# Graph attention with residual and layer normalization on one NeuronCore: the previous block's normalization steps placed one to two quarters later in the engines' order

## The chip, the cores and the metric

The kernel runs on 1 core of one Trainium2 chip. The metric is the device time of that core in microseconds (us). Five engines work side by side, each on its own list of instructions in order, and meet only through semaphores: TensorE (PE, with its weight loads shown as PEld), VectorE (DVE), ScalarE (ACT), GpSimd (POOL) and SyncE (SP), which here only issues DMA transfers.

## The reference

A graph attention layer over 4096 nodes with 256 features and 4 heads of 64, then a residual and a layer normalization:

```python
Wh = (H @ W).reshape(n, 4, 64)
sl = einsum('nhd,hd->nh', Wh, a_l); sr = einsum('nhd,hd->nh', Wh, a_r)
e = leaky_relu(sl[:, :, None] + sr.T[None, :, :], 0.2)
e = where(mask[:, None, :], e, -inf)          # mask = adj + eye > 0
out = einsum('nhm,mhd->nhd', softmax(e, axis=2), Wh).reshape(n, 256)
x = layernorm(x + elu(out), eps=1e-5)
```

## The kernel before, in words

The exponential of a leaky ReLU is one of two products of a factor of the row and a factor of the column, and which of the two applies is the sign of sl + sr. So the kernel makes no 4096 x 4096 exponential. It keeps, for each head, sign bits and mask bits as fp8 weights, and lets TensorE sum precomputed column parts (`parts`) under them.

**Tiling.** The 4096 rows are handled in 8 blocks of 512 (`NB`), each block in 4 units, one for each head (`H`), each unit in 4 quarters of 1024 columns (`NQ`). A quarter is called here by its step within the block, 0 to 15, which is `NQ * h + k`. "Quarter 3" is the last of head 0, "quarter 7" the last of head 1, and so on. The first block (0), blocks 1 to 6 and the last block (7) are separate code; blocks 1 to 6 are one hardware loop (`Fori`) on each engine.

**One quarter.** The sign of sl + sr is taken in eight pieces of 128x512. ScalarE takes the first five or six (`compare`, lines 459 to 473, activations on L468; the table `SHARE` says how many), VectorE the rest (L623). VectorE then joins signs and mask (`signs`, L637), which waits for ScalarE's pieces of the same quarter (`cmp_act`), and splits off the positive half (`positive`, L643). TensorE does 64 matmuls (L382), the first 32 once `signs` is done, the other 32 once `positive` is done, and then counts `quarter_done` up. There are four buffers for signs and bits, so ScalarE's `compare` of quarter g waits only for VectorE's `signs` of quarter g - 4.

**Order on VectorE in a step g.** `signs(g)`, its pieces of quarter g + 1, `positive(g)`; in each fourth step (3, 7, 11, 15) the sums of the head before (`add_sums`, L656 to L659); in even steps the conversion of one 512x512 piece of the next block's adjacency to bytes (`to_bytes`, L600). Then, where the constants of line 49 say so, a part of the epilogue of the block before.

**Order on ScalarE in a step g.** Its pieces of quarter g (`compare`); in steps 2, 6, 10 and 14 four scaled copies of the head before out of PSUM (`scale_d`, L483) stand between the last four pieces, and the first of them waits until TensorE has finished the last quarter of that head (step 6 waits for quarter 3, step 10 for quarter 7). Then a part of the epilogue, where line 49 says so.

**The epilogue of the block before** runs within the next block, so that it lies beside that block's quarters:

- `divide` on VectorE (L667 to L673), at `AT_DIVIDE`: the attention output y1.
- `exponential` on ScalarE (L492), at `AT_EXP`: exp(y1) for the ELU; waits for `divide`.
- `add_residual` and `moments` on VectorE (L682 to L700), at `AT_FINISH`: ELU, residual, mean and variance; waits for `exponential`. GpSimd then takes the inverse root (L333).
- `shifts` on VectorE (L704), at `AT_SHIFTS`: waits for the inverse root.
- `normalize` on ScalarE (L498), at `AT_NORM`: waits for `shifts`.
- `store` on ScalarE's DMA queue (L504), at `AT_STORE`.

```python
for k in range(NQ):                                                # ScalarE, unit
    compare(c, h, k, sums_of(c, h, k, K_SCALE, LATE_SCALE))
    if epilogue and NQ * h + k == AT_EXP:
        exponential(c - 1, c - 1)
    if epilogue and NQ * h + k == AT_NORM:
        normalize(c - 1)
```

**SyncE's queue** (`during`, from line 262) is written out by hand. It issues adjacency loads (L211), transposes of the byte pieces into the mask (L220), and loads of the sl rows (L227). In its midst it waits for `sum_done` (the end of `add_residual`) to reload the residual input `xin` (L231); the adjacency load of piece 5 and the transpose of piece 3 of the next block stand behind that wait.

After block 7 a tail does the last epilogue with nothing beside it (lines 573 to 579 and 847 to 853); it doesn't use the constants of line 49.

Of the kernel before, what the change touches and what calls it, by code (L numbers as in the profile page):

```python
# [18 lines left out]
def graph_attention(nc, x, adj, w, a_l, a_r, sl_rows, out):  # L19
# [26 lines left out]
    LATE_SCALE = {(2, 1): (0, 0), (3, 0): (0, 1), (3, 3): (0, 2)}  # L46
    LATE_ADD = {(2, 2): (0, 0), (3, 1): (0, 1), (3, 3): (0, 2)}

    AT_DIVIDE, AT_EXP, AT_FINISH, AT_SHIFTS, AT_NORM, AT_STORE = 3, 4, 4, 5, 7, 7
    POOL_HEADS = 3  # L50
    ALL, FIRST, LAST = (0, H), (0, H - 1), (H - 1, H)
    BIT = 0x20
# [826 lines left out]
```

How the kernel before makes its waits and increments, by code:

```python
            def load_adj(c, q):  # L202
                if isinstance(c, int):
                    src = adj[c * BLK:(c + 1) * BLK, q * BLK:(q + 1) * BLK]
                else:
                    src = adj.rearrange("(c r) m -> c r m", r=BLK)[c, :, q * BLK:(q + 1) * BLK]
                if not isinstance(c, int) or NB * c + q >= 2:
                    sp.wait_ge(bytes_ready, NB * c + (q - 1))
                rows_of = src.rearrange("(g p r) m -> g p r m", g=2, r=2)
                for g in range(2):
                    sp.dma_start(adj_in[:, q % 2, 2 * g:2 * g + 2], rows_of[g]).then_inc(adj_loaded[q % 2], 16)
# [1 line left out]
            def turn_mask(c, q):  # L213
                sp.wait_ge(bytes_ready, NB * c + (q + 1))
                sp.sem_inc(mask_free, 1)
                by = adj_by[:, q % 2, :].bitcast(U16).rearrange("p (g m) -> p g m", g=2)
                to = mask[:, c & 1, q, :].bitcast(U16).rearrange("p (b g n) -> p b g n", b=SUB, g=2)
                for g in range(2):
                    sp.dma_start_transpose(to[:, :, g, :], by[:, g, :]).then_inc(mask_landed[q % 2], 16)
# [1 line left out]
            def load_sl(c, h):  # L222
                if not isinstance(c, int) or c >= 1:
                    sp.wait_ge(cmp_act, 4 * H * (c - 1) + (4 * h + 4))
                    sp.wait_ge(cmp_dve, 4 * H * (c - 1) + (4 * h + 4))
                src = sl_rows.rearrange("h (c n) -> c h n", n=BLK)[c, h:h + 1, :]
                sp.dma_start(slb[:, h, :], src.to_broadcast([P, BLK])).then_inc(sl_loaded[h], 16)
```

## Time and profile before

| what | value |
|---|---|
| time, median of 3 runs | 654.44 us (653.19 to 656.05) |
| profiled execution, its own time | 655.04 us |
| its span, first to last instruction | 653.3 us |
| busy: PE / DVE / ACT / POOL | 82% / 87% / 84% / 12% of the span |
| mean granted TensorE clock | 0.934 |
| mean rate of the HBM traffic over the span | 136 GB/s |

No engine is busy all the time, and three are busy for more than 80% of it. The table alone does not say which of them sets the pace; that is read from who waits for whom, and from the timeline of one block. A start in the timeline is in us from the start of the span. On VectorE and ScalarE an instruction is shown to its last write, and the next one starts some 0.1 us before that, so the length of a stretch is read from start to start and not from the sum of durations.

### The profile page before, as it was taken

To read this page: it belongs to the slowest core of one execution; us is meant where nothing else is said; L and a number is where in the kernel's file an instruction comes from. 1 tells how busy PE (TensorE), PEld (TensorE's weight loads), DVE (VectorE), ACT (ScalarE), POOL (GpSimd) and SP (SyncE) were. 2 spreads that over 40 slices of the span, in tenths; PEclk is the share of its full clock that TensorE was granted. 3 is DMA by queue.
4 is the path that set the end of the run, shared out by engine and by line. 5 is a ranking of instruction groups with operands and counts; after the bars stand their busy time and mean duration, and the time that the engine had idled before them with its cause. 6 is when DMAs were issued, how large, how long until landed. Compare 5 with 4: busy or idle time off the path is not lost.

```text
span 653.3 us, 21092 instructions
## 1 busy us (share of the span) xinstructions
PE 538.6 (82%) x8419; PEld 523.1 (80%) x8419; DVE 566.3 (87%) x974; ACT 547.0 (84%) x992; POOL 76.7 (12%) x60
## 2 busy tenths in 40 slices
PE   3957334799979979997999799988999799996991
PEld 3745234799979979987999799988999799996991
DVE  3457799788798999989998999899989998989984
ACT  1455799687889997999799979997999799989962
POOL 2545588100000000000000000000000000001000
PEclk9978858799999989999899989998999899998996
DMA  7999622548488989898989877998799869621000
GB/s 258 203 325 251 187 44 58 157 124 221 100 219 193 179 156 219 181 177 170 203 204 193 167 196 209 188 182 183 179 194 218 168 167 199 128 38 42 27 2 32
DMA packets 122440, 106.82 MB, mean 164 GB/s; under 512 B 72656, under 2 KB 85456, under 8 KB 122352
## 3 DMA queue, kind: packets, MB, share of 16 engines
q1 hardware_dynamic: 118128, 101.28, 69.3%
q10 hardware_dynamic: 4224, 4.19, 2.0%
q8 instruction: 76, 1.25, 0.8%
q14 instruction: 12, 0.10, 0.0%
HBM read 84.41 MB, written 4.26 MB: 136 GB/s over the span
## 4 chain that ended last, share of the span: by engine, by line
issue 83%; DVE 6%; PE 4%; DMA 2%; SPq 2%; POOL 2%; ACT 1%; POOLq 0%; DVEq 0%
DVE store_parts L793 3%; PE acc L421 3%; POOL store_parts L349 1%; DMA bits<-in_x 1%; SPq L220 1%; PE tb L395 1%; DVE adj_by L600 1%; DMA mask<-adj_by 1%; DVE bits L637 1%; DVE wmax L744 1%; SPq L211 1%; ACT y L498 0%; DVE mask L726 0%; ACT y L526 0%; POOL rstd L333 0%
## 5 line engine op out<-in xcount | busy, mean ns | idle before, releaser
L382 PE MATMUL acc<-store_parts,bits 128*128 128x130 f16 x8192 | 490.4, 225 | 71.0 <-issue 31.4
L382 PEld LDWEIGHTS acc<-store_parts,bits 128*128 128x128 fp8e4 x8192 | 484.6, 100 | 76.7 <-issue 76.7
L468 ACT ACTIVATE sgn<-slb,slr 128x512 int8<-128x512 f32 x674 | 427.9, 720 | 4.7 <-ACT y L498 4.7
L637 DVE SCALAR_TENSOR_TENSOR bits<-sgn,mask 128x1024 uint32<-128x1024 uint32 x128 | 157.0, 1226 | 31.5 <-ACT sgn L468 19.8
L623 DVE TENSOR_SCALAR sgn<-slb,nsr 128x512 uint8<-128x512 f32 x286 | 123.4, 481 | 0.0
L600 DVE TENSOR_SCALAR adj_by<-adj_in 128x2048 uint8<-128x2048 int32 x64 | 81.2, 1268 | 11.4 <-DMA mask<-adj_by 9.9
L643 DVE TENSOR_SCALAR bits<-bits 128x1024 uint32<-128x1024 uint32 x128 | 90.2, 704 | 0.3
L333 POOL TENSOR_TENSOR rstd<-var,half 128x4 f32<-128x4 f32 x8 | 9.7, 1212 | 520.8 <-DVE var L700 520.8
L483 ACT ACTIVATE scratch<-acc,cn 128x130 f32<-128x130 f32 x128 | 46.0, 362 | 18.7 <-PE acc L382 15.4
L454 ACT ACTIVATE sgn<-slb,slr 128x512 int8<-128x512 f32 x64 | 40.5, 707 | 0.0
L492 ACT ACTIVATE y<-y 128x1024 f32<-128x1024 f32 (+2 forms) x9 | 8.7, 962 | 33.5 <-DVE y L673 33.5
L421 PE MATMUL acc<-wext,mask 128*128 128x264 f32 x128 | 32.4, 410 | 0.5 <-ACT y L526 0.5
L340 POOL TENSOR_TENSOR store_parts<-y,near 128x1024 f32<-128x1024 f32 x14 | 28.3, 2043 | 37.0 <-ACT near L529 37.0
L526 ACT COPY y<-acc 128x1024 f32<-128x1024 f32 x8 | 8.1, 1014 | 26.7 <-DVE slr L734 26.7
L421 PEld LDWEIGHTS acc<-wext,mask 128*128 128x128 f32 x128 | 25.8, 207 | 5.2 <-issue 0.8
L793 DVE SCALAR_TENSOR_TENSOR store_parts<-store_parts,far 128x260 f16<-128x260 f32 x56 | 26.4, 543 | 1.3 <-POOL store_parts L349 1.3
L349 POOL TENSOR_SCALAR store_parts<-store_parts,far 128x260 f16<-128x260 f32 x20 | 25.8, 1308 | 9.9 <-DVE store_parts L793 5.2
L498 ACT ACTIVATE y<-y,shift,rstd 128x256 f32<-128x256 f32 x32 | 16.6, 597 | 4.4 <-DVE shift L704 4.4
L395 PE MATMUL tb<-ident,bits 128*128 128x128 f32 x64 | 11.8, 346 | 10.1 <-DMA bits<-in_x 9.2
L656 DVE TENSOR_TENSOR scratch<-acc,scratch 128x390 f32<-128x390 f32 x32 | 17.8, 558 | 1.9 <-ACT scratch L483 1.9
L395 PEld LDWEIGHTS tb<-ident,bits 128*128 128x128 f32 x64 | 10.2, 182 | 10.7 <-issue 10.4
L548 ACT ACTIVATE store_parts<-store_parts,far 128x260 f16<-128x260 f32 x36 | 15.3, 505 | 1.5 <-DVE far L784 1.3
(66 smaller groups left out, 150.4 us busy)
## 6 DMA issues: line engine op xcount, KB each, us to landing
adj_in<-in_adj SPq DMA_DIRECT2D x128, 512.0 KB, 5.0
slb<-sl_rows SPq DMA_DIRECT2D x32, 256.0 KB, 4.6
bits<-in_x SPq DMA_DIRECT2D x8, 512.0 KB, 6.6
xin<-in_x SPq DMA_DIRECT2D x8, 512.0 KB, 4.0
out<-y ACTq DMA_DIRECT2D x8, 512.0 KB, 3.3
mask<-adj_by SPq DMA_TRANSPOSE x128, 5.2
wext<-in_L_gnn_W SPq DMA_DIRECT2D x1, 256.0 KB, 2.8
mask<-in_L_gnn_a_l SPq DMA_DIRECT2D x1, 128.0 KB, 3.5
```

The costliest lines, as they stand in the source:

```text
L349: last = nc.gpsimd.tensor_scalar(parts[:, q, :, h, 1, 0:DK1], products(q)[:, 1, :, h, :], far[:, 1, q, h:h + 1], None, ALU.mult)
L382: last = nc.tensor.matmul(acc[:, bank, col:col + PW], by[i][:, q, b, s, :], parts[:, QB * k + q, b, h, i, :], start=first, stop=final, ski ...
L395: last = nc.tensor.transpose(tb[:, kk, s * P:(s + 1) * P], x_slot(q)[:, s, kk * P:(kk + 1) * P], ident[:])
L421: last = nc.tensor.matmul(acc[:, s, 0:WX], xt[:, q % 2, kk, s * P:(s + 1) * P], wext[:, kk, :], start=kk == 0, stop=kk == KT - 1)
L454: last = nc.scalar.activation(to[:, q % QB, b, :], slb[:, h, :], ACT.Sign, bias=slr[:, q, b, H + h:H + h + 1])
L468: last = nc.scalar.activation(to[:, q, b, :], slb[:, h, :], ACT.Sign, bias=slr[:, QB * k + q, b, H + h:H + h + 1])
L483: ins = nc.scalar.activation(td[:, s, :], acc[:, bank, col:col + PW], ACT.Copy, scale=cn[:, c, s, h:h + 1])
L600: nc.vector.tensor_scalar(adj_by[:, q % 2, :].rearrange("p (g m r) -> p g r m", g=2, r=2), adj_in[:, q % 2].rearrange("p (g r) m -> p g r ...
L623: last = nc.vector.tensor_scalar(to[:, q, b, :], slb[:, h, :], nsr[:, QB * k + q, b, h:h + 1], 255.0, ALU.is_le, ALU.mult)
L637: nc.vector.scalar_tensor_tensor(out=pairs[k][1], in0=sgn[:, k, :], scalar=FLIP, in1=m, op0=ALU.bitwise_xor, op1=ALU.bitwise_and).then_inc ...
L643: nc.vector.tensor_scalar(pairs[k][0], pairs[k][1], FLIP, 2, ALU.bitwise_and, ALU.logical_shift_right).then_inc(pair_ready, 1)
L793: last = nc.vector.scalar_tensor_tensor(out=parts[:, q, :, h, i, DK1:PW], in0=products(q)[:, i, :, h, :], scalar=far[:, i, q, h:h + 1], in ...
```

## The change

Five constants of the order change; the work is the same. `exponential` goes from the end of step 4 to the end of step 5, `add_residual` and `moments` from 4 to 6, `shifts` from 5 to 8, `normalize` from 7 to 9 and `store` from 7 to 9. `divide` stays at 3. They hold for blocks 1 to 7, seven epilogues; the tail is not touched.

```diff
-    AT_DIVIDE, AT_EXP, AT_FINISH, AT_SHIFTS, AT_NORM, AT_STORE = 3, 4, 4, 5, 7, 7
+    AT_DIVIDE, AT_EXP, AT_FINISH, AT_SHIFTS, AT_NORM, AT_STORE = 3, 5, 6, 8, 9, 9
```

## Rows read from the trace of the kernel before

**Rows 1.** Who waited for whom, whole span: us, times, longest; then GpSimd's group.

```profile
ACT y L492 <- DVE y L673: 33.5, 9, 4.9
...
DVE bits L637 <- ACT sgn L468: 19.8, 19, 3.1
...
L333 POOL TENSOR_TENSOR rstd<-var,half 128x4 f32<-128x4 f32 x8 | 9.7, 1212 | 520.8 <-DVE var L700 520.8
```

**Rows 2.** Timeline of VectorE, steps 4 to 10 of block 2: start, us, instruction, idle before.

```profile
252.27 1.22 DVE L637 SCALAR_TENSOR_TENSOR bits<-sgn,mask 128x1024 uint32<-128x1024 uint32 x1
...
255.94 1.22 DVE L682 SCALAR_TENSOR_TENSOR y<-y,xin 128x1024 f32<-128x1024 f32 x1
...
260.77 1.23 DVE L637 SCALAR_TENSOR_TENSOR bits<-sgn,mask 128x1024 uint32<-128x1024 uint32 x1 [0.18 <-issue]
...
263.31 0.15 DVE L704 SCALAR_TENSOR_TENSOR shift<-mv,rstd 128x4 f32<-128x4 f32 x1
263.38 1.22 DVE L637 SCALAR_TENSOR_TENSOR bits<-sgn,mask 128x1024 uint32<-128x1024 uint32 x1
...
267.44 1.22 DVE L637 SCALAR_TENSOR_TENSOR bits<-sgn,mask 128x1024 uint32<-128x1024 uint32 x1
...
271.52 1.23 DVE L637 SCALAR_TENSOR_TENSOR bits<-sgn,mask 128x1024 uint32<-128x1024 uint32 x1 [0.33 <-ACT sgn L468]
...
275.20 1.23 DVE L637 SCALAR_TENSOR_TENSOR bits<-sgn,mask 128x1024 uint32<-128x1024 uint32 x1
...
279.64 1.23 DVE L637 SCALAR_TENSOR_TENSOR bits<-sgn,mask 128x1024 uint32<-128x1024 uint32 x1 [1.82 <-ACT sgn L468]
```

**Rows 3.** Timeline of ScalarE over the same steps.

```profile
252.47 1.06 ACT L492 ACTIVATE y<-y 128x1024 f32<-128x1024 f32 x1 [3.98 <-DVE y L673]
...
258.94 0.35 ACT L483 ACTIVATE scratch<-acc,cn 128x130 f32<-128x130 f32 x1
...
261.79 3.17 ACT L468 ACTIVATE sgn<-slb,slr 128x512 int8<-128x512 f32 x5
264.85 2.08 ACT L498 ACTIVATE y<-y,shift,rstd 128x256 f32<-128x256 f32 x4
...
267.62 9.30 ACT L468 ACTIVATE sgn<-slb,slr 128x512 int8<-128x512 f32 x15 [0.69 <-ACT y L498]
276.83 0.34 ACT L483 ACTIVATE scratch<-acc,cn 128x130 f32<-128x130 f32 x1
```

**Rows 4.** The exponential in the timeline of blocks 1, 3 and 4.

```profile
184.80 1.06 ACT L492 ACTIVATE y<-y 128x1024 f32<-128x1024 f32 x1 [3.20 <-DVE y L673]
...
320.08 1.06 ACT L492 ACTIVATE y<-y 128x1024 f32<-128x1024 f32 x1 [3.95 <-DVE y L673]
...
387.67 1.06 ACT L492 ACTIVATE y<-y 128x1024 f32<-128x1024 f32 x1 [3.96 <-DVE y L673]
```

**Rows 5.** Timeline of TensorE: runs of matmuls without a gap, and the gap before each.

```profile
194.47 5.70 PE L382 MATMUL acc<-store_parts,bits 128*128 128x130 f16 x69 [4.60 <-DVE bits L637]
...
281.01 3.79 PE L382 MATMUL acc<-store_parts,bits 128*128 128x130 f16 x64 [0.57 <-DVE bits L637]
...
308.27 21.07 PE L382 MATMUL acc<-store_parts,bits 128*128 128x130 f16 x320 [4.24 <-issue]
...
376.33 19.54 PE L382 MATMUL acc<-store_parts,bits 128*128 128x130 f16 x320 [4.70 <-issue]
```

**Rows 6.** Windows: length, busy time of PE, PEld, DVE, ACT, POOL, PEclk, DMA share, GB/s.

```profile
308.27:314.10 5.83, 5.83 (x55) 5.83 (x56) 5.83 (x10) 5.83 (x11) 0.00 (x0) 0.50 0.79 209
376.33:379.00 2.67, 2.67 (x26) 2.67 (x27) 2.67 (x6) 2.67 (x6) 0.00 (x0) 0.50 0.75 224
```

**Rows 7.** Timeline of TensorE in the last block, from its quarter 4 on.

```profile
590.29 3.79 PE L382 MATMUL acc<-store_parts,bits 128*128 128x130 f16 x64 [1.41 <-DVE bits L637]
...
597.91 41.44 PE L382 MATMUL acc<-store_parts,bits 128*128 128x130 f16 x704 [3.83 <-DVE bits L637]
```

**Rows 8.** The page's DMA issues: number and us to landing.

```profile
mask<-adj_by SPq DMA_TRANSPOSE x128, 5.2
```

## The prediction

> **What bounds the kernel now.** I read the waits of the whole span first, since three engines are over 80% busy and busy time alone can't rank them. ScalarE's longest wait is the exponential's for `divide`, 33.5 us in 9 times, and VectorE waited 19.8 us for ScalarE's sign pieces [rows 1]. So two engines wait for each other in turn. The timeline of block 2 shows where. I count in us from the start of `signs` of step 4 (252.27), called t = 0 in each block. VectorE starts steps 5, 6, 7, 8, 9 and 10 at 8.50, 11.11, 15.17, 19.25, 22.93 and 27.37, and it idles only 0.33 before step 8 and 1.82 before step 10, both for ScalarE [rows 2]. ScalarE idles 3.98 until the exponential at 0.20 and then never waits for another engine up to step 10 [rows 3]. So ScalarE comes too early to step 4, waits there, pays the normalization (264.85 to 267.62, 2.77 us with the wait of the store) and is late at steps 8 and 10. That costs 2.15 us a block. The other blocks repeat it: from exponential to exponential 67.6 us [rows 3, 4]. All else in a loop block is VectorE's own work: 67.6 - 2.15 = 65.4 us. TensorE has gaps, but a special one: at each turn of the hardware loop it idles 4.2 to 5.0 us (two shown, 4.24 and 4.70) and then runs at the granted clock of 0.50, 1.2 GHz, for 2.7 to 5.8 us [rows 5, 6]. In the last block it runs without a gap from quarter 5 to its end [rows 7], so there TensorE sets the pace.
>
> **The parts, with their prices.** *What is removed.* With the exponential after step 5, ScalarE does that step's six pieces in the idle time. A piece is 9.21 / 15 = 0.614 us [rows 3], six are 3.68, so it is ready at -3.78 + 3.68 = -0.1, and y1 at 0.20: 3.98 us of waiting become 0.3. That makes ScalarE 3.7 us early and takes away VectorE's two waits: a gain of 2.15 us a block, if nothing takes their place.
>
> *What VectorE's order becomes.* Without the residual (255.94 to 260.77, 4.83 us) step 4 lasts 3.67. Step 5 lasts 2.54, step 6 4.06, step 7 3.75 (271.52 - 0.33 - 267.44), step 8 3.68, step 9 2.62 [rows 2]. The residual now follows step 6 and the shift (0.07 in the queue) step 8. The same instructions run, so VectorE's own sum stays 65.4.
>
> *New wait at step 10 (certain by the order).* The shift is the last thing of VectorE's step 8, so it comes out when step 9 begins. ScalarE takes the normalization after its pieces of step 9, which it has long done (below), so it waits for the shift, starts about 0.13 after VectorE's step 9, needs 2.77, and only then does its step 10, six pieces with the four scaled copies among them: 4.65 us, from 267.62 + 12 x 0.614 = 274.99 to 279.64 [rows 2, 3]. VectorE can start step 10 at 0.13 + 2.77 + 4.65 = 7.55 after step 9, not 2.62: it stands 4.93 us. Before, two steps lay between shift and normalization (263.31 and 264.85, no wait); now only one does, and the heaviest step of ScalarE stands right behind it.
>
> *New wait at step 6.* The exponential ends at 1.16; three pieces (1.84) more, and ScalarE wants its first scaled copy at 3.0. This copy needs TensorE's quarter 3. Before, it started at 6.67 [rows 3]. A quarter at full clock is (21.07 - 2.92) / 5 = 3.63 us, and quarter 3 ends one quarter before the run of five that the loop's turn begins: at 325.71 in block 3 (t = 5.8) and 392.24 in block 4 (t = 4.8) [rows 4 to 6]; the other three loop blocks lie between, mean 5.2. So the copy now waits for TensorE. How late TensorE is depends on step 10 of the block before: TensorE will have done quarter 9 by about 30.5 and gets quarter 10 at 34.4, an idle 3.9 us. The idle stretches of 4.60, 4.24, 4.70 and 3.83 were each followed by half clock [rows 5 to 7], so I expect it here. What one such drop costs is half of the slow stretch, 1.3 to 2.9 us [rows 6], and I take 1.9, nearer the short one, since the longer stretch is the rarer; TensorE's small gaps after step 10 (0.57 shown, the rest 0.27 each) take back 0.75 of it. Quarter 3 then ends at 5.2 + 1.15 = 6.4, and ScalarE's step 6 is out at 6.4 + 2.85 = 9.2. VectorE could have started at 3.67 + 2.54 = 6.2: it stands 3.0 us. Bounds: 4.8 without a drop gives 7.65 and 1.4 us; 5.8 + 2.9 - 0.75 = 8.0 gives 10.8 and 4.6 us. I take 3.0, as the idle stretch lies nearest to the 3.83 that had a drop.
>
> The rows show that half clock follows these idle stretches. The Trainium skill, TensorE: Matmul & The Clock Gate, section "HAM oscillation — how this bites in real kernels", says that long gaps between bursts of matmuls put the array back to half rate again and again; the trace agrees, with 0.50 after each loop turn. By the rule the 3.0 stands; without it the wait would be 5.2 + 2.85 - 6.2 = 1.9 us, and the total 5.5 us less.
>
> *Block 1* has no loop turn ahead of it: quarter 3 ends at 194.47 - 4.60 - 3.63 = 186.2, 1.6 us after its step 4 (184.60) [rows 4, 5]. That is before 3.0, so only step 10 costs there.
>
> *Last block.* It is TensorE's: 588.93 (step 4) to 639.35 is 50.4 us, 1.5 of it lost to the slow clock after its idle 3.83 [rows 7]. After the change that idle moves away: step 6 starts at 5.8, step 7 at 13.4, step 9 at 20.7 (its steps are those above, less 1.13 for the byte conversion that it lacks (3.67 - 2.54), plus 0.39 for each further piece). The normalization ends at 23.6, ScalarE's four pieces and copies of step 10 at 27.1, and TensorE begins quarter 10 at 28.3 after an idle of 2. Six quarters of 3.63 to 3.66 end at 50.2. So this block costs nothing either way; from -1 to +3 if the idle 2 also lowers the clock.
>
> *Moved with them at no cost.* The inverse root on GpSimd (1.2 us on average [rows 1]) has steps 7 and 8, 7.4 us, before the shift. The store's issue goes with the normalization, within the 2.77. On SyncE's queue the reload of `xin` waits for `sum_done`, and behind it stand the load of piece 5, the transpose of piece 3 and the next block's first sl rows. The first two wait anyway for the byte conversion of step 6, which now comes just ahead of the residual, so they go out about 3 us later against that step. A transpose lands in 5.2 us [rows 8] and is needed by the conversion in step 10, over 15 us later. If that cover were gone, those 3 us would stand in each block.
>
> **The sum.** Steps 4 to 4, over six periods. The first: 4.93 - 2.15 = 2.8. The other five: 3.0 + 4.93 - 2.15 = 5.8 each, 29.0. Last block and tail 0. In all +31.8 us. Against the profiled execution (655.04) that is 686.8; the median is 0.6 lower, 654.44, which gives 686.2, and I say 686. The likeliest case's own range: 2.8 + 5 x (1.4 + 2.78) = 23.7 gives 678; 2.8 + 5 x (4.6 + 2.78) = 39.7, with 1 to 2 in the last block, gives 696.
>
> **The rivals.**
> *Only step 10 costs.* If TensorE's quarter 3 is done by t = 3.0, the wait at step 6 is gone: 654.4 + 6 x 2.78 = 671. For it: block 1 is so already. Against: five blocks have it at 4.8 or later. It would need the loop's turn to be hidden when TensorE comes to it.
> *TensorE becomes the bound.* Quarter 7 also has an idle of some 2 us ahead of it. If each of the new gaps lowers the clock for the longer stretch of 5.8 us, quarter 3 ends at 8 to 9, VectorE stands over 5 us at step 6, and the last block loses 3: 654.4 + 2.8 + 5 x 8 + 3 = 700. For it: each drop is paid again through the loop's turn. A sentence of the Trainium skill, Runtime: NRT & Kernel Launch, section "Instruction fetch mechanics", fits: a taken branch to code outside the fetched pages stalls until the target is fetched, so the turn starts only when TensorE reaches it. Against: gaps of 1.41 and less show no drop.
> *Faster.* If ScalarE had the normalization behind it before VectorE needs step 10, both old waits go and nothing comes: 654.4 - 6 x 2.15 = 641.5. It decides on one point: ScalarE would have to start the normalization 2.77 + 4.65 - 2.62 = 4.8 us before VectorE's step 9, with the shift out by then. The order puts the shift 0.07 before step 9, so this holds only if I misread the order.
> *No change.* The moved steps would all have to lie in slack, with the old waits kept: 654.4.
>
> **How the numbers follow.** The likeliest case 0.74, only step 10 0.12, TensorE as the bound 0.08, faster 0.04, no change 0.02. The range runs from just below the 671 case to 699, near the 700 case: the cases left out, with the edge of the likeliest, are under 2 in 10. A measurement of this kernel tells about 0.5%, 3.3 us, from no change. Slower by more: 0.74 + 0.12 + 0.08 = 0.94.
>
> **What would show it.** In the changed profile: the exponential waits under 0.5 us for `divide`; the normalization waits some 6 us for the shift in every block from 1 to 7; VectorE's `signs` waits about 5 us for ScalarE before step 10 and 1.4 to 4.6 before step 6 in blocks 2 to 6, not in block 1; the scaled copy of step 6 waits for TensorE; a second stretch at clock 0.50 after step 10; step 4 to step 4 73.4 us, in the first period 70.4. A normalization that doesn't wait, or a period under 67 us, would prove me wrong.

## The result, and the profile after

The changed kernel takes 681.09 us (median of 4 runs, 678.96 to 684.21) against 654.69 before (also a median of 4 runs): a ratio of 1.0409, 95% interval 1.0384 to 1.0435. The forecast was 686.0, with a range of 670 to 699 and 0.94 on slower. The profiled execution has a span of 682.4 us against 653.3. It is the slowest of the four, 684.21 us, 3.1 us above the median; every reading of the changed kernel's trace is of this one.

No engine has more instructions. ScalarE is busy for 548.0 us against 547.0, VectorE for 566.2 against 566.3. Only TensorE is busy for longer, 547.8 us against 538.6, with the same 8419 matmuls, at a mean granted clock of 0.926 against 0.934. What changed is who waits for whom. These rows are from the view of all waits of the changed kernel: us in total, times, longest.

```profile
PE acc L382 <- DVE bits L637: 54.1, 23, 4.9
DVE bits L637 <- ACT sgn L468: 49.6, 18, 5.0
ACT y L498 <- DVE shift L704: 45.9, 8, 6.0
...
ACT scratch L483 <- PE acc L382: 26.1, 9, 5.3
```

The exponential's 33.5 us are gone from the top (8.7 us are left, 7.3 of them in the tail). VectorE's wait for ScalarE has grown from 19.8 to 49.6 us [rows 1]. The normalization, which waited only in the tail before (4.4 us), now waits 45.9 us. The chain is closed: ScalarE waits for VectorE's shift, then VectorE waits for ScalarE.

The timeline of VectorE in block 3 of the changed kernel answers to [rows 2]. Step 4 begins at 329.02.

```profile
329.02 1.22 DVE L637 SCALAR_TENSOR_TENSOR bits<-sgn,mask 128x1024 uint32<-128x1024 uint32 x1
...
332.69 1.22 DVE L637 SCALAR_TENSOR_TENSOR bits<-sgn,mask 128x1024 uint32<-128x1024 uint32 x1
...
337.78 1.23 DVE L637 SCALAR_TENSOR_TENSOR bits<-sgn,mask 128x1024 uint32<-128x1024 uint32 x1 [2.48 <-ACT sgn L468]
...
341.84 1.22 DVE L682 SCALAR_TENSOR_TENSOR y<-y,xin 128x1024 f32<-128x1024 f32 x1
...
346.62 1.23 DVE L637 SCALAR_TENSOR_TENSOR bits<-sgn,mask 128x1024 uint32<-128x1024 uint32 x1
...
354.14 0.15 DVE L704 SCALAR_TENSOR_TENSOR shift<-mv,rstd 128x4 f32<-128x4 f32 x1
354.22 1.22 DVE L637 SCALAR_TENSOR_TENSOR bits<-sgn,mask 128x1024 uint32<-128x1024 uint32 x1
...
361.75 1.23 DVE L637 SCALAR_TENSOR_TENSOR bits<-sgn,mask 128x1024 uint32<-128x1024 uint32 x1 [4.92 <-ACT sgn L468]
```

VectorE stands twice: 2.48 us before step 6 (337.78) and 4.92 us before step 10 (361.75). The shift comes at 354.14, right ahead of step 9. ScalarE over the same steps shows why; it answers to [rows 3].

```profile
329.22 1.06 ACT L492 ACTIVATE y<-y 128x1024 f32<-128x1024 f32 x1 [0.26 <-DVE y L673]
330.18 1.93 ACT L468 ACTIVATE sgn<-slb,slr 128x512 int8<-128x512 f32 x3
334.94 0.37 ACT L483 ACTIVATE scratch<-acc,cn 128x130 f32<-128x130 f32 x1 [2.83 <-PE acc L382]
...
354.33 2.08 ACT L498 ACTIVATE y<-y,shift,rstd 128x256 f32<-128x256 f32 x4 [6.01 <-DVE shift L704]
...
357.08 1.95 ACT L468 ACTIVATE sgn<-slb,slr 128x512 int8<-128x512 f32 x3 [0.67 <-ACT y L498]
```

The wait for `divide` shrank from 3.98 to 0.26 us. In its place ScalarE waits 2.83 us for TensorE in step 6 and 6.01 us for the shift at 354.33. From the shift to VectorE's step 10 runs one chain: the normalization and its store to 357.08, then the six pieces and four copies of step 10 to 361.75.

The other blocks repeat it with one difference. These rows are VectorE's waits in block 1 (step 10) and in blocks 2, 4, 5 and 6 (step 6).

```profile
215.78 1.23 DVE L637 SCALAR_TENSOR_TENSOR bits<-sgn,mask 128x1024 uint32<-128x1024 uint32 x1 [4.98 <-ACT sgn L468]
...
264.82 1.23 DVE L637 SCALAR_TENSOR_TENSOR bits<-sgn,mask 128x1024 uint32<-128x1024 uint32 x1 [2.52 <-ACT sgn L468]
...
409.79 1.22 DVE L637 SCALAR_TENSOR_TENSOR bits<-sgn,mask 128x1024 uint32<-128x1024 uint32 x1 [1.53 <-ACT sgn L468]
...
483.39 1.23 DVE L637 SCALAR_TENSOR_TENSOR bits<-sgn,mask 128x1024 uint32<-128x1024 uint32 x1 [3.14 <-ACT sgn L468]
...
555.82 1.22 DVE L637 SCALAR_TENSOR_TENSOR bits<-sgn,mask 128x1024 uint32<-128x1024 uint32 x1 [1.95 <-ACT sgn L468]
```

Block 1 has no wait at step 6, only that at step 10. In blocks 2 to 6 the wait at step 6 is 2.52, 2.48, 1.53, 3.14 and 1.95 us, mean 2.32; that at step 10 is 4.91 to 4.98 in all six blocks.

TensorE has three gaps a block where it had one long one: at the turn of its loop (the run of 448 matmuls behind it is quarters 0 to 6), ahead of quarter 7 and ahead of quarter 10. These are rows of its timeline from quarter 10 of block 1 to block 6. The windows after it give, behind the length, the busy time of PE, PEld, DVE, ACT and POOL, and then the granted clock (PEclk).

```profile
217.15 3.79 PE L382 MATMUL acc<-store_parts,bits 128*128 128x130 f16 x64 [2.52 <-DVE bits L637]
...
229.13 11.04 PE L382 MATMUL acc<-store_parts,bits 128*128 128x130 f16 x192 [0.28 <-DVE bits L637]
244.38 28.36 PE L382 MATMUL acc<-store_parts,bits 128*128 128x130 f16 x448 [4.21 <-issue]
275.04 11.38 PE L382 MATMUL acc<-store_parts,bits 128*128 128x130 f16 x192 [2.31 <-DVE bits L637]
290.17 23.55 PE L382 MATMUL acc<-store_parts,bits 128*128 128x130 f16 x384 [3.76 <-DVE bits L637]
318.51 27.18 PE L382 MATMUL acc<-store_parts,bits 128*128 128x130 f16 x448 [4.78 <-DVE bits L637]
347.99 12.67 PE L382 MATMUL acc<-store_parts,bits 128*128 128x130 f16 x192 [2.30 <-DVE bits L637]
363.12 23.45 PE L382 MATMUL acc<-store_parts,bits 128*128 128x130 f16 x384 [2.46 <-DVE bits L637]
390.81 26.89 PE L382 MATMUL acc<-store_parts,bits 128*128 128x130 f16 x448 [4.24 <-issue]
...
435.14 3.79 PE L382 MATMUL acc<-store_parts,bits 128*128 128x130 f16 x64 [2.46 <-DVE bits L637]
...
463.05 28.25 PE L382 MATMUL acc<-store_parts,bits 128*128 128x130 f16 x448 [4.90 <-DVE bits L637]
...
536.55 27.18 PE L382 MATMUL acc<-store_parts,bits 128*128 128x130 f16 x448 [4.26 <-DVE bits L637]
```

```profile
275.10:279.00 3.90, 3.83 (x66) 3.69 (x67) 3.77 (x8) 0.26 (x1) 0.00 (x0) 1.00 1.09 288
290.20:294.00 3.80, 3.80 (x45) 3.80 (x46) 3.80 (x6) 3.80 (x7) 0.00 (x0) 0.64 0.03 9
348.00:352.60 4.60, 4.60 (x54) 4.60 (x55) 4.47 (x10) 0.33 (x1) 0.00 (x0) 0.64 1.46 258
363.12:366.30 3.18, 3.18 (x30) 3.18 (x31) 3.18 (x6) 3.18 (x6) 0.00 (x0) 0.50 0.03 7
435.14:439.00 3.86, 3.78 (x64) 3.61 (x64) 3.86 (x7) 3.86 (x7) 0.00 (x0) 1.00 0.34 64
```

The clock falls after the gap ahead of quarter 10 in blocks 2 and 3 (290.17 and 363.12), as expected, and in blocks 5 and 6. In blocks 1 and 4 it does not: quarter 10 (217.15, 435.14) takes 3.79 us, and PEclk is 1.00. In block 3 it also falls after the gap of 2.30 us at 347.99; in block 2 the gap of 2.31 us was followed by full clock.

From step 4 of block 1 (185.56) to step 4 of block 7 (618.71) the changed kernel needs 433.15 us, the kernel before 404.33 (184.60 to 588.93). That is 28.8 of the 29.1 us that the span grew; up to step 4 of block 1 the changed kernel is 1.0 us later, and from step 4 of block 7 on it is 0.7 us shorter.

### The profile page after: what moved, and what is told of

It is laid out like the page before. It is cut to its first block, busy times and chain, and to the rows that moved or that the text cites. A ratio compares the mean times of both kernels' runs of the same rounds, so it can differ in the third digit from the quotient of the medians.

```text
span 682.4 us, 21092 instructions
## 1 busy us (share of the span) xinstructions
PE 547.8 (80%) x8419; PEld 532.5 (78%) x8419; DVE 566.2 (83%) x974; ACT 548.0 (80%) x992; POOL 76.1 (11%) x60
## 4 chain that ended last, share of the span: by engine, by line
issue 83%; DVE 6%; PE 4%; DMA 2%; SPq 2%; POOL 2%; ACT 1%; POOLq 0%; DVEq 0%
DVE store_parts L793 3%; PE acc L421 3%; POOL store_parts L349 1%; SPq L220 1%; DMA bits<-in_x 1%; PE tb L395 1%; DVE adj_by L600 1%; DMA mask<-adj_by 1%; DVE bits L637 1%; DVE wmax L744 1%; SPq L211 0%; ACT y L498 0%; DVE mask L726 0%; ACT y L526 0%; POOL rstd L333 0%
## 5 line engine op out<-in xcount | busy, mean ns | idle before, releaser
L382 PE MATMUL acc<-store_parts,bits 128*128 128x130 f16 x8192 | 499.1, 226 | 90.5 <-DVE bits L637 54.1
L382 PEld LDWEIGHTS acc<-store_parts,bits 128*128 128x128 fp8e4 x8192 | 493.6, 101 | 96.0 <-issue 95.6
L637 DVE SCALAR_TENSOR_TENSOR bits<-sgn,mask 128x1024 uint32<-128x1024 uint32 x128 | 156.8, 1225 | 61.4 <-ACT sgn L468 49.6
L600 DVE TENSOR_SCALAR adj_by<-adj_in 128x2048 uint8<-128x2048 int32 x64 | 81.1, 1267 | 11.7 <-DMA mask<-adj_by 10.3
L498 ACT ACTIVATE y<-y,shift,rstd 128x256 f32<-128x256 f32 x32 | 16.6, 589 | 45.9 <-DVE shift L704 45.9
L404 PE MATMUL acc<-ident,slr 128*4 128x128 f32 x32 | 5.3, 292 | 13.6 <-DVE slr L734 13.6
```

The lines of the kernel that those rows point to most:

```text
L382: last = nc.tensor.matmul(acc[:, bank, col:col + PW], by[i][:, q, b, s, :], parts[:, QB * k + q, b, h, i, :], start=first, stop=final, ski ...
L600: nc.vector.tensor_scalar(adj_by[:, q % 2, :].rearrange("p (g m r) -> p g r m", g=2, r=2), adj_in[:, q % 2].rearrange("p (g r) m -> p g r ...
L637: nc.vector.scalar_tensor_tensor(out=pairs[k][1], in0=sgn[:, k, :], scalar=FLIP, in1=m, op0=ALU.bitwise_xor, op1=ALU.bitwise_and).then_inc ...
```

## The experiments

Two theories stood against each other. The first: the cost is two waits of the order. At step 10 the shift is one step ahead of the normalization, with ScalarE's longest step behind it; at step 6 the scaled copy wants TensorE's quarter 3, which the turn of the hardware loop makes late. The second: the cost is in the late residual, which starves TensorE and holds back SyncE's queue, or TensorE sets the pace and an earlier ScalarE gains nothing.

The order of the constants is always divide, exponential, residual, shifts, normalization, store. The medians of the kernel before beside these runs are 654.6 to 654.8 us.

**Normalization and store at 11.**

```diff
-3, 5, 6, 8, 9, 9
+3, 5, 6, 8, 11, 11
```

> Normalization and store moved on from step 9 to step 11, all else as after the change. Theory (the wait at step 10 comes from the shift being only one step ahead of the normalization, with ScalarE's longest step behind it): VectorE's 4.9 us before step 10 go in all six periods; the wait at step 6 for TensorE's quarter 3 stays in blocks 2 to 6, at about 1.9 us, since TensorE no longer idles before quarter 10. 646 to 652 us, a little below the kernel before. Rival (the cost sits with the residual at step 6, which starves TensorE and holds back SyncE's queue; the normalization only shows it): about 681 us, with VectorE's wait moved on to step 12.

Measured: 657.5 us, ratio 1.0045 (1.0025 to 1.0066). The wait before step 10 is gone with the residual still at step 6, so most of the cost is not the residual's. The total missed my 646 to 652 us. VectorE's waits in block 2 and ScalarE's beside them show what was left out.

```profile
260.55 1.22 DVE L637 SCALAR_TENSOR_TENSOR bits<-sgn,mask 128x1024 uint32<-128x1024 uint32 x1 [2.06 <-ACT sgn L468]
...
294.80 1.23 DVE L637 SCALAR_TENSOR_TENSOR bits<-sgn,mask 128x1024 uint32<-128x1024 uint32 x1 [0.70 <-ACT sgn L468]
```

```profile
257.71 0.37 ACT L483 ACTIVATE scratch<-acc,cn 128x130 f32<-128x130 f32 x1 [2.41 <-PE acc L382]
...
274.69 0.37 ACT L483 ACTIVATE scratch<-acc,cn 128x130 f32<-128x130 f32 x1 [1.76 <-PE acc L382]
```

The wait at step 6 stayed at 2.1 to 2.4 us, not 1.9, though TensorE no longer idles ahead of quarter 10. In step 10 the scaled copy now waits 1.76 us for quarter 7, which comes late since its signs stand behind the residual; with the normalization after it, step 14 is 0.7 us late (294.80). Over blocks 1 to 6 VectorE's waits for ScalarE at steps 12 and 14 come to 5.9 us, which the forecast did not have; that is most of the miss. That the late residual is what costs them is argued from the order: no run has the normalization at 11 and the residual earlier.

**Only shift, normalization and store late.**

```diff
-3, 5, 6, 8, 9, 9
+3, 4, 4, 8, 9, 9
```

> Exponential and residual back at step 4, only shift (8), normalization and store (9) late. Theory: only the wait of about 4.9 us before step 10 is added, the old 0.33 and 1.82 go, ScalarE still waits 4.0 us for divide, no wait at step 6 (the residual covers it): 654.7 + 6 x 2.78 = 671 us. Rival (the cost sits with the late residual): about 654 us, as before.

Measured: 671.7 us, ratio 1.025 (1.0211 to 1.0289). The exponential and the residual stand where they stood before, and 17 of the 26 us are there. VectorE's step 10 of block 2 has the same wait, and the exponential its old one:

```profile
284.75 1.22 DVE L637 SCALAR_TENSOR_TENSOR bits<-sgn,mask 128x1024 uint32<-128x1024 uint32 x1 [4.92 <-ACT sgn L468]
```

```profile
254.72 1.06 ACT L492 ACTIVATE y<-y 128x1024 f32<-128x1024 f32 x1 [3.97 <-DVE y L673]
```

**The changed kernel with TensorE's loop written out.**

```diff
-            with pe.Fori(1, NB - 1) as c:
+            for c in range(1, NB - 1):
```

> The changed kernel with TensorE's hardware loop over blocks 1 to 6 written out, so that it has no loop turn. Theory (step 6 waits because the turn of the loop and the slow clock behind it make quarter 3 late): VectorE's 1.5 to 3.1 us before step 6 in blocks 2 to 6 go, the 4.9 us before step 10 stay; 681 - 5 x 2.3 = 669.5 us. Rival (quarter 3 is late because of the idle stretch before quarter 10 and its slow clock alone, or because TensorE is the bound): the wait at step 6 stays above 1 us, 676 to 681 us.

Measured: 671.6 us, ratio 1.0248 (1.0211 to 1.0285). No step 6 of any block waits any more; step 10 does as before, and ScalarE's wait for the shift is a little longer. In block 2:

```profile
287.33 1.22 DVE L637 SCALAR_TENSOR_TENSOR bits<-sgn,mask 128x1024 uint32<-128x1024 uint32 x1 [4.92 <-ACT sgn L468]
```

```profile
279.91 2.08 ACT L498 ACTIVATE y<-y,shift,rstd 128x256 f32<-128x256 f32 x4 [6.38 <-DVE shift L704]
```

So the wait at step 6 is the doing of the loop turn together with the slow clock behind it; this run takes both away and does not tell them apart. My 669.5 took 5 x 2.3 off 681; by the six waits that are left it is 654.6 + 6 x 2.78 = 671.3, and that is what came. The 681 was a median and the 2.3 was read from the slowest execution.

**The kernel before with TensorE's loop written out**, as a control: the same edit with 3, 4, 4, 5, 7, 7.

> The kernel before with TensorE's loop over blocks written out. Theory (in the kernel before VectorE and ScalarE set the pace, TensorE's loop turn is covered): no change, 653 to 656 us, VectorE still waits 0.33 and 1.82 a block. Rival (TensorE's loop turn costs in every order): 645 us or less.

Measured: 656.0 us, ratio 1.0021 (1.0006 to 1.0036). The turn cost nothing in the order of before; it was covered by the residual in step 4 (the run that moves only the exponential, below, keeps the residual there and has no wait at step 6 either).

**The shift one step earlier.**

```diff
-3, 5, 6, 8, 9, 9
+3, 5, 6, 7, 9, 9
```

> The changed kernel with only the shift one step earlier, at 7 instead of 8. Theory: the wait before step 10 shrinks by the length of VectorE's step 8 (3.7 us), from 4.9 to 1.2 to 1.4 us; the wait before step 6 stays at 1.5 to 3 us in blocks 2 to 6: 681 - 6 x 3.6 = 659.5, 657 to 662 us. Rival (the cost at step 10 is that of ScalarE doing the normalization right there, wherever the shift is): 676 to 681 us.

Measured: 656.1 us, ratio 1.0028 (1.0009 to 1.0048). This one step is worth 25 of the 26 us. The wait before step 10 fell from 4.92 to 1.14 us, by one VectorE step:

```profile
280.03 1.22 DVE L637 SCALAR_TENSOR_TENSOR bits<-sgn,mask 128x1024 uint32<-128x1024 uint32 x1 [1.14 <-ACT sgn L468]
```

The waits at step 6 are 2.98, 2.08, 2.13, 2.06 and 1.39 us, mean 2.13. The total is some 1 us under my 657 to 662. From step 4 of block 1 to that of block 7 it is 4.7 us slower than before, as the waits say: 5 x 2.13 + 6 x 1.15 - 6 x 2.15. The last block gave back 2.5 (47.9 us from its step 4 to TensorE's end, against 50.4): its longest gap on TensorE is now 2.23 us, with a granted clock of 1.00 behind it, where it was 3.83 [rows 7], with 0.50 behind it from 597.91 to 600.20.

**Exponential and residual at 5, shift at 6, normalization at 9.**

```diff
-3, 5, 6, 8, 9, 9
+3, 5, 5, 6, 9, 9
```

> Exponential at 5, residual at 5, shift at 6, normalization and store at 9. Theory: the shift is three steps ahead of the normalization, so no wait there; the residual at the end of step 5 covers the wait for quarter 3; ScalarE no longer waits 4.0 us for divide. What is left is VectorE's own work, 65.4 us a block: 641.5 to 645 us. Rival (a ScalarE that runs earlier only moves its wait to TensorE, which then sets the pace): within 1% of the kernel before, 650 to 655 us.

Measured: 646.9 us, ratio 0.9866 (0.9827 to 0.9905), faster than the kernel before, but 2 us above my 641.5 to 645. Step 10 still waits 0.24 to 1.70 us, in block 1 (0.48) for a transposed mask piece and in the others for ScalarE. Block 3, VectorE's step 10 and ScalarE's scaled copy of step 6:

```profile
343.93 1.23 DVE L637 SCALAR_TENSOR_TENSOR bits<-sgn,mask 128x1024 uint32<-128x1024 uint32 x1 [1.25 <-ACT sgn L468]
```

```profile
323.24 0.37 ACT L483 ACTIVATE scratch<-acc,cn 128x130 f32<-128x130 f32 x1 [2.84 <-PE acc L382]
```

The residual covers VectorE's wait for this copy, but ScalarE loses 2.84 us of its lead by it.

**Only the exponential moved.**

```diff
-3, 5, 6, 8, 9, 9
+3, 5, 4, 5, 7, 7
```

> Only the exponential moved, from step 4 to 5; residual 4, shift 5, normalization and store 7 as in the kernel before. Theory: ScalarE's 4.0 us of waiting for divide becomes 0.3, the residual in step 4 covers the scaled copy's wait for quarter 3, the shift stays two steps ahead, so VectorE's 0.33 and 1.82 go or shrink to under 0.8: 642 to 647 us. Rival (an early ScalarE only moves its wait to TensorE): 650 to 655 us.

Measured: 649.4 us, ratio 0.9918 (0.9893 to 0.9942). Faster, but 2 us above the range, near the rival. In block 2 ScalarE's scaled copy of step 6 waited 3.61 us for TensorE, and VectorE's old waits were all there, 0.38 and 1.82 us; in blocks 3 and 6, where the copy waited 1.90 and 1.80 us, only 0.71 before step 10 was left. In blocks 4 and 5 the copy waited 3.27 and 3.67 us and VectorE 1.77 to 2.25. The rival is half right: with TensorE's loop in place an early ScalarE passes part of its wait on to TensorE.

**Exponential and residual at 5, shift at 6, normalization at 9, with TensorE's loop written out.**

```diff
-3, 5, 6, 8, 9, 9
+3, 5, 5, 6, 9, 9
-            with pe.Fori(1, NB - 1) as c:
+            for c in range(1, NB - 1):
```

> Exponential 5, residual 5, shift 6, normalization 9, and TensorE's loop written out. Theory: the remaining waits of VectorE before step 10 (0.3 to 1.7 us, from the scaled copy of step 6 that waits for quarter 3) go too; only VectorE's own work is left: 641 to 643 us. Rival (these waits come from the normalization's place): 646 to 648 us, as with the loop.

Measured: 641.8 us, ratio 0.9801 (0.9785 to 0.9818). VectorE waits for ScalarE only 6.4 us in the whole run against 19.8; before step 10 it stands in block 2 alone, for 0.82 us, and there for a transposed mask piece. It is faster than both kernels, by 12.9 us against the kernel before. That this equals 6 x 2.15 is in part chance: in the profiled executions the six periods gave 12.3 us, block 7 and the tail 2.5, and 1.6 was lost up to step 4 of block 1.

## Why the prediction was right, and where it was off

- *The wait at step 10.* Predicted 4.93 us in each of blocks 1 to 6; measured 4.91 to 4.98. The normalization waited 6.0 us for the shift in these blocks, as the text said, and 5.4 in block 7. Two experiments set its dose: one step more between shift and normalization brought it to 1.14, two steps later for the normalization to zero. With the late shift and normalization alone the kernel takes 671.7 us, where 671 was forecast for a kernel with nothing else.
- *The gain.* ScalarE's wait for `divide` fell to 0.26 us (under 0.5 predicted), and VectorE's old 2.15 us a block went.
- *Block 1.* No wait at step 6; its period was 70.47 us against 70.4 predicted.
- *The wait at step 6.* The mechanism was right: the scaled copy waits for quarter 3, in blocks 2 to 6, and goes when the loop turn goes. The size was off, and it is the term that failed: 2.32 us on average against 3.0, within the bounds of 1.4 and 4.6. Over five blocks that is 3.4 us. The six periods grew by 28.8 us where the sum had 31.8, and the profiled execution took 684.21 us where the sum, against the profiled execution before, had 686.8. The rest of the distance between 686 and the median of 681.09 is that the median lies 3.1 us below this execution, and no trace shows one of the faster ones.
- *What was mis-sized in it.* I had carried 1.15 us of TensorE's slow clock after quarter 10 over to quarter 3 of the next block. The clock fell there in four of the six blocks. Where it fell, quarters 10 to 15 took 23.45 to 23.55 us, against 23.02 without a drop (block 1, 217.15 to the end of the run at 229.13), and TensorE ended quarter 15 0.5 to 0.7 us after VectorE's step 0 (in block 2 at 313.72, from the run that starts at 290.17, step 0 at 313.07), where it was 0.1 before. Three of these four have a loop turn behind them (2, 3 and 5), so the carry-over is 0.3 us a block on average. The kernels without that gap, the shift at 7 and the normalization at 11, had 2.1 and 2.2 us at step 6 on average, which gives 0.2 us for it, less than the spread between blocks. The 1.9 us that the prediction gave for no carry-over was nearer to the 2.32. The Trainium skill, TensorE: Matmul & The Clock Gate, section "HAM oscillation — how this bites in real kernels", says that long gaps between bursts of matmuls put the array back to half rate again and again. The trace agrees for all gaps of 3.7 us and more in these blocks, with granted clocks of 0.50 to 0.73 in windows of 4 to 6 us behind them, and for some of the shorter ones.
- *The idle stretch ahead of quarter 10.* Predicted 3.9 us in every block. It was 3.74 to 3.76 in blocks 2, 5 and 6 and 2.46 to 2.52 in blocks 1, 3 and 4, where TensorE had run slowly since the gap ahead of quarter 7 and so came later to it. The prediction left out such a drop in its likeliest case.
- *The last block.* Predicted to cost nothing. From step 4 of block 7 to the end of the span it was 63.7 us against 64.4 before.
- *SyncE's queue.* The load of piece 5 and the transpose of piece 3 went out behind the residual, as said. It cost nothing: in blocks 1 to 7 VectorE waited for a transfer only once, 0.55 us before step 0 of block 1, where the kernel before also stood 0.55 us. (Its byte conversions waited 11.7 us in all against 11.4, but all of that before 46 us, ahead of these blocks.)
- *The rivals.* Without the loop turn the kernel lands on the price of "only step 10 costs" (671.6 against 671). "Faster" wanted the normalization to start 4.8 us before VectorE's step 9, with the shift out by then; the shift came at 354.14, 0.08 ahead of step 9 at 354.22. "TensorE becomes the bound" wanted drops after each new gap and over 5 us at step 6. Its drops came in part, ahead of quarter 7 in blocks 1, 3 and 4, but the wait at step 6 never passed 3.14 us, and in block 4, behind the block with two drops, it was the shortest, 1.53.

The wait at step 6 ranges from 1.5 to 3.1 us with two things together. TensorE begins behind the turn 4.30, 5.44, 4.78, 5.02 and 4.91 us after VectorE's step 0 in blocks 2 to 6, and its run of seven quarters then lasts 28.36, 27.18, 26.89, 28.25 and 27.18 us, with the slow clock at its start. Their sum less the wait at step 6 is 30.1 us in all five blocks, so these two explain the whole spread. What stays open is why the gap at the turn varies from 4.2 to 4.9 us and the slow stretch behind it in length.

## What to carry to other kernels

When two engines hand work to each other in program order, count the steps between the producer and the consumer against what the consumer must still do before the producer needs it again: here one step of 2.6 us stood against 7.55 us of work, where one step more still left 1.14 us and two steps more (the shift at 6) left no wait of the normalization. Moving a step later removes the wait in front of it, but everything that it used to hide is bare: the residual in step 4 had covered TensorE's loop turn. Move the waiting step (the exponential) and leave enough steps between shift and normalization; then the same idea gains 1.3% in place of losing 4%, and 2% with TensorE's loop written out as well.

## What the runs showed of the hardware that was not expected

TensorE's granted clock fell after gaps of only 2.3 us in some blocks (2.30 us at 347.99, PEclk 0.64 in the window behind it) and not in others (2.31 us at 275.04, PEclk 1.00). The same holds for two gaps of 2.46 us (0.50 behind that at 363.12, 1.00 behind that at 435.14) and, in the run with only shift, normalization and store late, for gaps of 3.42 us ahead of quarter 10 (0.56 behind that at 286.12, 1.00 behind that at 356.56). So a gap's length alone did not decide it here. Blocks 1 to 7 of the kernel before had gaps of 1.5 us and less, with no drop, and of 3.8 us and more, with one, and none in between.

Writing out TensorE's loop over six blocks, which makes its code longer, cost 1.4 us where the turn was covered (ratio 1.0021, 1.0006 to 1.0036) and gained 9.5 and 5.2 us where it was not.
